# A two-layer graph network: the next node tile's first four products issued behind linear, the turn of y ahead of it

### Which function is being tuned?

```python
xj0, xj1 = _split(node_features[col])
m0, m1 = _tp(xj0, xj1, e0, e1, wm000, wm011, wm101, wm110)      # message of an edge
d0, d1 = _lin(xj0, xj1, lm0, lm1)
msgs = _merge(m0 + d0, m1 + d1)
agg = jax.ops.segment_sum(msgs, row, num_segments=N)            # edge sum
a0, a1 = _split(agg)
x0, x1 = _split(node_features)
u0, u1 = _tp(x0, x1, a0, a1, wu000, wu011, wu101, wu110)        # bilinear update of a node
ud0, ud1 = _lin(x0, x1, lu0, lu1)
return node_features + _merge(u0 + ud0, u1 + ud1)
...
x = _layernorm(x + _L0_gnn_ref(x, ...), axis=-1)
x = _layernorm(x + _L1_gnn_ref(x, ...), axis=-1)
```

### What does the change do?

TensorE: products 0 to 3 of tile t are issued in step t behind linear, between the last messages and the table work, and no longer at the start of step t + 1. The turn of y goes ahead of linear, into the bank `s_ps`, where the first layer had `turn_ps`. ScalarE: the norm's statistics (`deviation`) of tile n move to the end of the step that updates it; the last squares go ahead of the norm; one pass over blocks 0 to 10 takes the place of two passes; the y copies come ahead of a message's copy. VectorE: the last addition of q goes behind the first mixed sum. The diff, cut to its core:

```diff
@@ VectorE node_step, layer 0
                     q_add(1)
                     mixed_mul(R0)
+                    mixed_sum(R0)
                     q_add(2)
-                    mixed_sum(R0)
                     mixed_mul(R0 + 1)
                     mixed_sum(R0 + 1)
@@ TensorE node_step
-                def bilinear(r):
-                    if not nodes:
+                def bilinear(r, n=n, nb=nb):
+                    if not within(n, 0, NT):
                         return
...
                     te.wait_ge(s["y_out"], Y_OUT * t + Y_OUT)
-                    if layer == 1 and nodes:
+                    if nodes:
                         te.wait_ge(s["y_turned_out"], 3 * t)
-                    to = (turn_ps, s_ps)[layer]
+                    if layer == 0 and within(c, 0, NCH):
+                        te.wait_ge(LS[1]["pay_out"], 8 * c + PAIRS)
+                    to = s_ps
...
-                bilinear(0)
-                bilinear(1)
                 message(0, 0)
                 message(0, 1)
-                bilinear(2)
+                bilinear(4)
                 message(0, 2)
-                bilinear(3)
+                bilinear(5)
                 message(0, 3)
-                bilinear(4)
-                bilinear(5)
                 sum_edges()
                 scalar_sums()
                 turn_q(0)
                 message(1, 0)
                 turn_q(1)
+                turn_y()
                 linear()
-                turn_y()
+                bilinear(0, t, b)
+                if edges:
+                    te.wait_ge(s["y_turned_out"], 3 * t + 3)
                 message(1, 1)
+                bilinear(1, t, b)
                 if rows:
...
                     table_turn(1, m, res[b], (s["normed"], t - 1))
                 message(1, 2)
+                bilinear(2, t, b)
                 if rows:
...
                     table_rows(1, m, node_ps[0:HM, 0:2 * S + 3 * V], turn_ps[0:HM, 0:3 * (2 * V + S)], *free)
+                bilinear(3, t, b)
                 message(1, 3)
@@ ScalarE node_step, layer 0
                 where(0)
                 paid(0, 0)
                 paid(0, 1)
-                if within(t, 2, NT + 2):
-                    deviation(layer, t - 2)
-                if edges:
-                    selections(0, 3 * t + 2, HOT[1], HOT[2])
-                paid(0, 2)
-                paid(0, 3)
-                normal()
                 if edges:
                     distances(0, k, HOT[2], HOT[3])
+                normal()
+                paid(0, 2)
                 if edges:
                     selections(0, 3 * t + 3, HOT[2], HOT[3]).then_inc(s["hot"], 1)
+                paid(0, 3)
                 where(1)
...
                 turned_q(1)
+                turned_y()
                 paid(1, 0)
+                if within(t, 0, NT - 1):
+                    distances(0, later(k), HOT[1], HOT[2])
                 linear_out()
-                turned_y()
+                paid(1, 1)
                 if within(t, 0, NT - 1):
-                    selections(0, 3 * t + 4, HOT[0], HOT[1])
-                paid(1, 1)
+                    selections(0, 3 * t + 5, HOT[0], HOT[2])
                 if rows:
                     table_turned(1, m)
+                if nodes:
+                    deviation(layer, n)
                 paid(1, 2)
                 if rows:
                     table_made(1, m, node_ps[0:HM, 0:2 * S + 3 * V], turn_ps[0:HM, 0:3 * (2 * V + S)])
                 paid(1, 3)
-                if within(t, 0, NT - 1):
-                    distances(0, later(k), HOT[1], HOT[2])
```

More of the change, by code:

```diff
@@ L1383, in node_step @@
                 turn_q(1)
+                turn_y()
                 linear()
-                turn_y()
+                bilinear(0, t, b)
+                if edges:
+                    te.wait_ge(s["y_turned_out"], 3 * t + 3)
                 message(1, 1)
+                bilinear(1, t, b)
                 if rows:
-                    if edges:
-                        te.wait_ge(s["y_turned_out"], 3 * t + 3)
                     if within(t, 3, NT + 2):
@@ L1597, in turned_y @@
                         ac.wait_ge(s["lin"], t - 1)
-                    frm = (turn_ps, s_ps)[layer]
+                    frm = s_ps
                     ac.copy(a2_t[b][:, :], frm[:, 2 * HM:3 * HM]).then_inc(s["y_turned_out"], 1)
@@ L1690, in _ @@
             distances(0, (0, 0, 0), HOT[0], HOT[1])
-            selections(0, 1, HOT[0], HOT[1])
             distances(0, (0, 0, 0), HOT[1], HOT[2])
+            selections(0, 2, HOT[0], HOT[2])
             step_sweep(ac, lambda k, chunk: node_step(0, k, chunk))
```

### Where does the old version spend its time?

How to read it: one execution, slowest core, us unless ns; L and a number is a source line. 1 busy time by engine, 2 the same in 40 slices (tenths; PEclk the granted TensorE clock), 3 DMA queues, 4 the chain that set the end, 5 groups by cost and what they waited for, 6 DMA issues and landing times.

```text
span 7615.1 us, 146088 instructions
## 1 busy us (share of the span) xinstructions
PE 5963.7 (78%) x52495; PEld 4882.6 (64%) x52495; DVE 5829.7 (77%) x7220; ACT 3786.2 (50%) x11678; POOL 5660.0 (74%) x4470
## 2 busy tenths in 40 slices
PE   3666666666666488888888888888867999999998
PEld 1445454544445467777777777777756778877887
DVE  3877777777777677777777777777737888888888
ACT  1222222222222245555555555555536777777776
POOL 1888888888888527777777777777776887888787
PEclk6777777777777789999999999999979999999999
DMA  6777777777776246766666766666642222222222
GB/s 172 226 222 218 222 220 224 220 221 221 222 222 191 101 135 218 234 225 223 230 223 224 236 218 225 230 220 222 227 145 93 96 95 91 92 97 94 91 92 75
DMA packets 693185, 1381.03 MB, mean 181 GB/s; under 512 B 106048, under 2 KB 500078, under 8 KB 666864
## 3 DMA queue, kind: packets, MB, share of 16 engines
q1 hardware_dynamic: 539727, 1090.23, 44.8%
q0 software_dynamic: 152736, 281.45, 10.8%
HBM read 587.20 MB, written 784.08 MB: 180 GB/s over the span
## 4 chain that ended last, share of the span: by engine, by line
PE 51%; DVE 23%; issue 15%; ACT 8%; DMA 1%; SPq 1%; POOL 0%; DVEq 0%; POOLq 0%; ACTq 0%
PE node_ps L1327 14%; DVE zs L1017 7%; PE prods_ps L1276 5%; PE prods_ps L1295 5%; ACT onehot L1676 4%; PE s_ps L1186 3%; PE prods_ps L1279 3%; DVE q L1027 2%; PE node_ps L1343 2%; PE prods_ps L1173 2%; DVE place L915 2%; PE m_ps L1343 2%; PE turn_ps L1314 2%; ACT q_t L1574 1%; PE m_ps L1204 1%
## 5 line engine op out<-in xcount | busy, mean ns | idle before, releaser
L627 POOL DMA_INDIRECT slots<-pay,slot_all x3136 | 3385.1, 1079 | 865.7 <-issue 833.0
L1327 PEld LDWEIGHTS node_ps<-msgs,onehot 128*125 128x125 f32 x6800 | 1061.1, 209 | 380.2 <-ACT onehot L1682 281.3
L1327 PE MATMUL node_ps<-msgs,onehot 128*125 128x160 f32 x6800 | 1109.8, 328 | 221.9 <-ACT onehot L1682 221.9
L1186 PE MATMUL s_ps<-ident,picks_sb 128*125 128x128 f32 x1568 | 441.0, 432 | 880.8 <-issue 878.9
L1676 ACT ACTIVATE onehot<-node_iota,msgs 128x125 f32<-128x125 f32 x3400 | 1031.3, 403 | 106.7 <-POOLq L689 105.8
L1063 DVE TENSOR_REDUCE upd<-work 125x48 f32<-125x3072 f32 x300 | 1003.0, 3343 | 3.4
L1186 PEld LDWEIGHTS s_ps<-ident,picks_sb 128*125 128x125 f32 x1568 | 350.4, 310 | 925.9 <-issue 920.2
L1050 DVE TENSOR_TENSOR work<-prods_ps,yv 125x1024 f32<-125x1024 f32 x800 | 930.9, 1215 | 10.7 <-DVE upd L1063 0.5
L1462 ACT COPY picks_sb<-s_ps 125x512 f32<-125x512 f32 x392 | 229.7, 586 | 1332.4 <-PE s_ps L1186 1329.2
L717 POOL TENSOR_TENSOR q<-xt,yv 125x3072 f32<-125x3072 f32 x100 | 547.8, 5478 | 347.8 <-PE turn_ps L1314 331.7
L702 POOL TENSOR_TENSOR q<-xt,yv 125x512 f32<-125x512 f32 x400 | 430.5, 1078 | 485.1 <-PE turn_ps L1314 460.6
(11 more groups left out here) (285 smaller groups left out, 14425.0 us busy)
## 6 DMA issues: line engine op xcount, KB each, us to landing
msgs<-slots SPq DMA_DIRECT2D x200, 1428.0 KB, 6.3
slots<-zero SPq DMA_DIRECT2D x183, 1386.0 KB
win<-table SPq DMA_DIRECT2D x784, 160.0 KB, 3.4
picks<-picks_sb SPq DMA_DIRECT2D x196, 512.0 KB, 3.0
picks_sb<-picks SPq DMA_DIRECT2D x196, 512.0 KB, 6.1
table<-tab SPq DMA_DIRECT2D x200, 350.0 KB
slots<-pay,slot_all POOLq DMA_INDIRECT x3136
spill_in<-spill_sums SPq DMA_DIRECT2D x200, 80.0 KB, 6.0
```

Source lines behind the costliest of these rows:

```text
L627: g.indirect_dma_start(out=slots[layer][:, :], out_offset=bass.IndirectOffsetOnAxis(ap=slot_all[:, j:j + 1], axis=0), in_=pay[q][:, j - UB ...
L1186: mm = te.transpose(s_ps[0:WROWS, P * j:P * j + P], pick_e[hh][:, UB // 2 * part + j, :, :].rearrange("p n c -> p (n c)"), ident[:, :])
L1327: te.matmul(node_ps[0:HM, 0:D], onehot[:, j, :], msgs[b][:, j, 0:D], start=(j == 0), stop=False)
```

### How long did it take before?

| | |
|---|---|
| median of 3 runs | 7606.18 us (7605.52 to 7615.35) |
| the profiled execution | 7616.88 us, span 7615.1 us |
| TensorE matmul busy | 5963.7 us, 78% |
| VectorE busy | 5829.7 us, 77% |
| GpSimd busy | 5660.0 us, 74% |
| ScalarE busy | 3786.2 us, 50% |

### Faster or slower?

Slower: a run takes 4.4% more time than it did.

The changed kernel takes 7949.72 us (median of 8 runs, 7938.81 to 7955.1), the kernel before 7610.28 us in the same comparison: a ratio of 1.0444, 95% interval 1.0432 to 1.0455. The forecast was 7,443 us.

The account below looks back on a forecast made before the run. The prediction took TensorE to set the pace in the first layer's node stage, with GpSimd's floor close. Net about 1.7 us a step over about 96 full steps, 165 us, gave 7,443 us, 8 in 10 between 7,365 and 7,540.

Parts of the forecast that it names:

- net about 1.7 us a step: First layer's node stage, TensorE: idle time won at edge sum and linear, less some 0.4 us for more product/message changes.
- The floor: GpSimd's scatters, issue gaps and outer products: 26.7 us a step, so no more than about 3 us can be won.
- The first half of the argument: Ahead of the edge sum: VectorE starts some 5 us sooner, the norm no longer holds the one-hots; 1.5 us goes.
- 1.5 were forecast: TensorE's idle time ahead of the edge sum: 1.5 of the 2.0 us a step expected to go.
- 0.6 of it had been forecast to go: TensorE's gap ahead of linear: the turn of y moves in and fills about 0.6 of its 0.98 us a step.
- The rival that was named: ScalarE: message pay copies behind four products make the last one-hot pass 1 us later, about 7,705 us; slower 0.07.

### Why was the prediction wrong?

**The main cause.** The kernel became slower because the change lengthened a loop through SyncE's in-order DMA queue until TensorE had to wait in it, and because TensorE's clock fell with that wait. The table rows of a step are stored ahead of the next load of slots in that queue, and ScalarE needs those slots for its first squares, which stand ahead of the second copy of q and so of linear. The change put three of the four products between linear and the table's last products, 4.2 us, and linear itself then ran at the lower clock, some 2.2 us longer; so the way from first squares to the table store became 16.1 us where it had been 10.2 us. The loop was then 34.3 us long in the step that was looked at, against 30.0 us for a whole step before, and TensorE stood still ahead of linear for 4.2 us a step, against 0.98. With nothing but the load of slots moved ahead of the table store in SyncE's queue, the changed kernel took 7207.81 us, 5.2% less than the kernel before, against 7949.72 us without the move; the same move in the kernel before gave 7604.19 us, no change. With the four products moved behind the table's products, the load untouched, it took 7609.85 us: the loss is gone, though a wait of 62.3 us for slots in 2,000 us is left of 204.7.

The longer way alone does not explain a loss. With the load moved and the clock at 1.00 the new order took 12.0 us from first squares to table store; with 7.5 us from store to the load's issue and 9.7 us to landing the loop would be 29.2 us at that clock, an estimate. That is above the 26.1 us that a step takes with the load out of the loop, so the slots are waited for, TensorE stands still ahead of linear, and the gain is gone. But it is not above the 30.0 us of before. By this estimate the loss comes from what the wait brought with it: the clock fell, the same work in the loop took longer, and the loop grew to some 34 us.

**The failed step: "net about 1.7 us a step".** That sum took the idle times of TensorE that the kernel before showed and credited the change with most of them. It had no term for a wait that the kernel before did not show, and so put it at nothing, without a reason. A step became 3.8 us longer instead of 1.7 us shorter. The load of slots was in no row of waits before, because it came some 3 us early, an estimate. A shorter step wants its slots sooner, and the new order delivers them later: 12.0 us from first squares to the table store even at full clock, where it was 10.2, and 16.1 us at the clock that the wait left. The prediction followed the work of the four compute engines round a step, and not the DMA queue, whose load depends on a store and so on the very table rows that the change delayed.

**The floor was one engine's work only.** The prediction named GpSimd's 26.7 us a step as the closest floor, so that no more than about 3 us could be won. It was a little high: with the load moved the step is 26.1 us, 3.9 us less than before, and a scatter takes 1,068 ns where it took 1,122. But a loop is a floor as well, and no engine's busy time shows it.

**What was right, and how far.** The first half of the argument held. The edge sum's idle time, 136.1 us over 2,000 us before, fell to 6.7 us after: 1.9 us a step where 1.5 were forecast; with the load moved, in a shorter step, it is 8.8 us. Without the slot wait, the idle time ahead of linear fell to 50.7 us, 0.66 a step against 0.98; 0.6 of it had been forecast to go, 0.3 went. TensorE's whole idle time there is 88.08 us of 2,000, 1.1 us in each of 76.75 steps, against 248.73 us, 3.7 us in each of 66.75 steps before. So with the load out of the way the idea of the change takes 2.6 us of idle time from a step, where 1.7 were forecast, and 1.3 us of TensorE's busy time besides.

**The clock was in no term.** TensorE's busy time for the same work of one step was 1751.27 / 66.75 = 26.2 us before, at a granted clock of 0.95; 1737.09 / 59.3 = 29.3 us after, at 0.85; and 1911.92 / 76.75 = 24.9 us with the load moved, at 1.00. Each of the three, times its clock, is 24.9 us: the difference is the clock's. Of the 3.8 us by which the step grew, 3.1 us are thus the same work of TensorE at a lower mean clock, and 0.7 us more idle time. In the step that was looked at, TensorE was nearly idle from 4034 to 4038 us at full clock, then had 0.50 (1.2 GHz) through linear and 0.65 through the products behind it; both lie in the loop, which so became longer still: linear's sixteen products on q took 3.36 us of the chain, against 1.90 us before. The Trainium skill, page "TensorE: Matmul & The Clock Gate", section "HAM oscillation — how this bites in real kernels", describes a kernel in which a wait for a load at each tile lowers the clock anew for each. These traces agree: mean clock 0.85 with the wait, 1.00 without it. By the estimate of 29.2 us for the loop at full clock, none of the 339 us would have been lost without the clock's fall; no run holds the clock and keeps the wait, so this is not shown.

**The rival that was named stood at another place.** The prediction's strongest way to the slower side, 7,705 us, was a later last one-hot pass, behind the copies of the messages. That wait shrank to 0.1 us a step. The direction was allowed for with a chance of 0.07, the mechanism was not.

**The order on ScalarE.** A rival reading, that the new order of TensorE itself is costly, falls with the 7207.81 us of the changed kernel with the load moved, since that keeps the order whole. Putting ScalarE's first eleven squares behind linear's copy, the load and TensorE's order untouched, also took nearly all of the loss back: 7643.96 us. It is not quite the time of before, since the table's products then wait 2.4 us a step for ScalarE.

### What carries over to other kernels?

Before work is pulled forward across a step, list each load that the step uses and what its issue waits for in its queue, by program order too, and count the spare time between landing and first use, at the step that is hoped for and not at the old one; a load that no engine waits for may have only 3 us to give. When a reordering that removes visible idle time makes the kernel slower, look for a loop: the chain of waits names a DMA and a run of queue issues in every step, as here. The cure may be one moved issue, and it may be worth nothing until the change makes it bind.

### What was not expected of the hardware?

A loop with a wait of 4.2 us a step cost more through the clock than through idle time: against the same order with the load moved, a step's idle time on TensorE is 4.4 against 1.1 us, 3.3 us more, and its busy time 29.3 against 24.9 us, 4.4 us more. A busy share of 87 to 88% before and after the change (1751.27 and 1737.09 of 2,000 us) hid a difference of 3.8 us a step, which the granted clock, 0.95 against 0.85, showed at once.

GpSimd's scatters did not become longer at the faster pace: 1,068 ns each with the load moved, at a DMA share of 0.80, against 1,122 ns before, at 0.68.
